# Involution: logits stored pixel by pixel, row maxima as reductions over contiguous taps, GpSimd's denominators copied by ScalarE, another order at the slot end

### What is the reference?

```python
feat = concatenate([x1[:, :, None] - unfold_patches(x2), subp], axis=1)
y = relu(bn_eval(feat, bn1_g, bn1_b, bn1_m, bn1_v))
y = conv1x1(y, cw1)
y = relu(bn_eval(y, bn2_g, bn2_b, bn2_m, bn2_v))
wgt = conv1x1(y, cw2, cb2)
wgt = softmax(wgt, axis=2)          # over the 49 taps
for i in range(7):
    for j in range(7):
        out = out + x3p[:, :, i:i + h, j:j + w] * wgt[:, :, 7 * i + j]   # 8 channels share one weight
```

### Which lines change?

The logits are stored with the seven taps of a kernel row innermost (`[pixel, tap]` in place of `[row, tap, column]`). The maximum over the taps was a running elementwise maximum of six instructions and a fold of three; it is now one reduction of seven neighbouring values per kernel row and one more over the seven results. ScalarE's store of the logits writes, and GpSimd's shift reads, with a stride of seven elements. The copies of the ten GpSimd taps' weights into the ninth plane move from GpSimd to ScalarE, with a semaphore of their own. At the slot end GpSimd does its last tap before its second early shift, and ScalarE the second exponential after the first weights and denominators. Three exponentials' places move, and two semaphores of the stage before are merged into one.

```diff
-EXP_NOW = {FOLD_AT + 1: 0, FOLD_AT + 2: 1}
-EXP_NEXT = {2: 2, 4: 3, 6: 4, 8: 5, 10: 6}
+EXP_FIRST_AT = FOLD_AT + 1
+EXP_NEXT = {2: 2, 4: 3, 6: 4, 7: 5, 9: 6}
...
-        lg = sb("lg", [P, K7, RW, K7, W])
+        lg = sb("lg", [P, K7, PW, K7])
...
-        run = sb("run", [P, RW, K7, W])
+        run = sb("run", [P, PW, K7])
...
                 if i == FREE_ROW and not b.early(1):
-                    pool.wait_ge(own_ready, 2 * OWN * b.n)
+                    pool.wait_ge(own_den, OWN * b.n)
+                    pool.wait_ge(own_ready, OWN * b.n)
+                l = lg[:, i].rearrange("p (h w) j -> p h j w", w=W)
                 m = mx[:].rearrange("p (h w) -> p h w", w=W).unsqueeze(2).broadcast_to([P, RW, K7, W])
-                pool.tensor_tensor(ex[:, i], lg[:, i], m, ALU.subtract).then_inc(shifted, 1)
+                pool.tensor_tensor(ex[:, i], l, m, ALU.subtract).then_inc(shifted, 1)
...
-                pool.tensor_copy(o[:, :, SHARE], w).then_inc(own_ready, 1)
...
                 if a:
                     shift(a, 0)
-                    shift(a, 1)
                 if b:
                     own(b, OWN - 1)
+                if a:
+                    shift(a, 1)
...
+            def own_denominators(b, k):
+                i, j = (ND + k) // K7, (ND + k) % K7
+                act.wait_ge(exped, b.q(i) + 1)
+                if k == 0 and not b.early(1):
+                    act.wait_ge(acc_done, b.n)
+                if k == 1 and not b.early(1):
+                    act.wait_ge(stored, 16 * RW * b.n)
+                if k >= 2:
+                    act.wait_ge(own_used, (OWN - 1) * b.n + k - 1)
+                act.activation(own_buf[k % 2][:, :, SHARE], ex[:, i, :, j, :], ACT.Copy).then_inc(own_den, 1)
...
-                    act.activation(lg[:, i, h:h + 2].rearrange("p h j w -> p h (j w)"), ps[:, k:k + 2, 0:CW],
-                                   ACT.Identity, bias=par[:, CB2:CB2 + 1]).then_inc(logit, 1)
+                    act.activation(lg[:, i, h * W:(h + 2) * W].rearrange("p (h w) j -> p h j w", w=W),
+                                   ps[:, k:k + 2, 0:CW].rearrange("p h (j w) -> p h j w", w=W), ACT.Identity, bias=par[:, CB2:CB2 + 1]).then_inc(logit, 1)
...
                     expo(a, 0)
-                    expo(a, 1)
...
-                    if a and u in EXP_NOW:
-                        expo(a, EXP_NOW[u])
+                    if a and u == EXP_FIRST_AT:
+                        expo(a, 0)
                     if a and u in FIRST_AT:
                         first(FIRST_AT.index(u))
+                    if b and u + 1 in OWN_AT:
+                        own_denominators(b, OWN_AT.index(u + 1))
                 if a:
                     weights(a, 0)
                     weights(a, 1)
                     denominators(a, 0)
+                    expo(a, 1)
...
                 def rowmax(i):
-                    if i == 0:
-                        return
                     v.wait_ge(logit, a.g(2 * i + 2))
-                    if i == 1 and b and not b.early(1):
+                    if i == 0 and b and not b.early(1):
                         v.wait_ge(divided, 2 * b.n)
-                    if i > 1:
-                        v.wait_ge(ranmax, NMAX * a.n + i - 1)
-                    v.tensor_tensor(run[:], lg[:, i], lg[:, 0] if i == 1 else run[:], ALU.max).then_inc(ranmax, 1)
+                    v.tensor_reduce(run[:, :, i], lg[:, i], AX.X, ALU.max).then_inc(ranmax, 1)
 
                 def fold():
-                    v.wait_ge(ranmax, NMAX * a.n + K7 - 1)
-                    v.tensor_tensor(run[:, :, 0:3], run[:, :, 0:3], run[:, :, 4:7], ALU.max).then_inc(ranmax, 1)
-                    v.wait_ge(ranmax, NMAX * a.n + K7)
-                    v.tensor_tensor(run[:, :, 0:2], run[:, :, 0:2], run[:, :, 2:4], ALU.max).then_inc(ranmax, 1)
-                    v.wait_ge(ranmax, NMAX * a.n + K7 + 1)
+                    v.wait_ge(ranmax, K7 * (a.n + 1))
                     if b:
                         v.wait_ge(shifted, K7 * a.n)
-                    v.tensor_tensor(mx[:].rearrange("p (h w) -> p h w", w=W), run[:, :, 0], run[:, :, 1], ALU.max).then_inc(maxed, 1)
+                    v.tensor_reduce(mx[:], run[:], AX.X, ALU.max).then_inc(maxed, 1)
...
                 def own(k):
-                    await_ge(own_ready, 2 * (OWN * b.n + k + 1))
+                    pe.wait_ge(own_den, OWN * b.n + k + 1)
+                    await_ge(own_ready, OWN * b.n + k + 1)
```

More of the change, by code:

```diff
@@ L97, in project_stage @@
         stored = [sem(f"stored{k}") for k in range(2)]
-        pf_out = sem("pf_out")
-        cwp_out = sem("cwp_out")
+        feat_out = sem("feat_out")
         x_v = x.rearrange("b (k p) s -> b k p s", p=P)
@@ L116, in position_features @@
                         sp.dma_start(pf_dram[2 * f + c].rearrange("i h x -> h i x"),
-                                     fparts[c * H:(c + 1) * H, f]).then_inc(pf_out, 16)
+                                     fparts[c * H:(c + 1) * H, f]).then_inc(feat_out, 16)
                 for w in range(3):
                     for f in range(3):
-                        sp.dma_start(cw1p18[w * 6 + f * 2:w * 6 + f * 2 + 2, :], cwparts[:, w, :]).then_inc(cwp_out, 16)
+                        sp.dma_start(cw1p18[w * 6 + f * 2:w * 6 + f * 2 + 2, :], cwparts[:, w, :]).then_inc(feat_out, 16)
             for b in range(B):
@@ L146, in _ @@
             sp.wait_ge(stored[1], 16 * (3 * (NBK // 2)))
-            sp.wait_ge(pf_out, 16 * 6)
-            sp.wait_ge(cwp_out, 16 * 9)
+            sp.wait_ge(feat_out, 16 * (6 + 9))
         @block.gpsimd
@@ L340 @@
 SCALE_AT = 1
-NMAX = K7 + 1
 class Blk:
@@ L390, in conv_stage @@
         cwp = sb("cwp32", [P, REL], BF16)
-        run = sb("run", [P, RW, K7, W])
+        run = sb("run", [P, PW, K7])
         mx = sb("mx", [P, PW])
-        den = run[:].rearrange("p h j w -> p (h j w)")[:, 0:B * W].rearrange("p (b w) -> p b w", w=W)
+        den = run[:].rearrange("p x i -> p (x i)")[:, 0:B * W].rearrange("p (b w) -> p b w", w=W)
         cw1 = sb("cw1bd", [P, REL])
@@ L425, in conv_stage @@
         passed = sem("passed")
+        own_den = sem("own_den")
         conv_v = conv_dram.rearrange("b c x -> (b c x)").rearrange("(l s b x) -> l (s b) x", s=SHARE, b=B, x=S)
```

### Where does the old version spend its time?

The page is one execution under the profiler, slowest core; times in us unless marked ns, Lnnn a source line. Parts: engine busy times, 40 slices in busy tenths (PEclk is TensorE's granted clock), DMA queues, the critical chain, the costliest instruction groups (busy, mean ns, idle before and its releaser), DMA issues. The chain is left out here.

```text
span 3855.3 us, 102021 instructions
## 1 busy us (share of the span) xinstructions
PE 3123.9 (81%) x42750; PEld 1554.9 (40%) x42750; DVE 2599.3 (67%) x2285; ACT 2021.6 (52%) x3476; POOL 1907.1 (49%) x976
## 2 busy tenths in 40 slices
PE   4767777888778777766999899989998999279897
PEld 1224444434334434323443344333434342257675
DVE  6259999999999999976555655565556553644412
ACT  1275556666666555523665466546664756342320
POOL 1269889988898898861330134012402240234332
PEclk9889999999989898887999999999999999689998
DMA  5611111112111111122011201220112010335443
GB/s 201 198 58 56 48 56 52 41 60 59 57 57 53 57 53 52 26 59 67 1 27 63 65 1 27 71 56 1 33 65 54 1 26 29 121 129 176 146 149 118
DMA packets 169451, 257.40 MB, mean 67 GB/s; under 512 B 81600, under 2 KB 128616, under 8 KB 165944
## 3 DMA queue, kind: packets, MB, share of 16 engines
q1 hardware_dynamic: 157120, 219.82, 18.9%
q0 software_dynamic: 11392, 31.02, 2.5%
q10 hardware_dynamic: 504, 0.05, 0.0%
HBM read 152.29 MB, written 79.27 MB: 60 GB/s over the span
## 5 line engine op out<-in xcount | busy, mean ns | idle before, releaser
L742 PE MATMUL ps<-prod,ident 32*32 32x504 f32 x17472 | 933.7, 645 | 257.4 <-issue 180.5
L679 DVE TENSOR_TENSOR prod<-ps,win 128x3584 f32<-128x3584 f32 x280 | 1054.4, 3790 | 95.9 <-PE ps L742 49.6
L1035 POOL TENSOR_TENSOR phk<-kv 128x768 f32<-128x768 f32 (+1 forms) x200 | 347.8, 1741 | 1088.8 <-ACT kv L1124 996.1
L742 PEld LDWEIGHTS ps<-prod,ident 32*32 32x32 f32 x17472 | 380.6, 108 | 466.4 <-issue 417.8
L1166 ACT ACTIVATE phq<-ps 128x896 f32<-128x896 f32 x448 | 384.1, 917 | 201.1 <-PE ps L1432 200.5
L457 POOL TENSOR_TENSOR y<-a1w,x2w 128x1568 f32<-128x1568 f32 x98 | 345.7, 3535 | 133.1 <-PE ps L723 116.3
L466 POOL TENSOR_TENSOR ex<-lg,mx 128x1568 f32<-128x1568 f32 x98 | 345.1, 3543 | 16.0 <-DVE mx L665 15.8
L1432 PE MATMUL ps<-qst,sel 96*128 96x448 bf16 x1120 | 292.1, 364 | 26.1 <-ACT phq L1166 7.4
L561 ACT ACTIVATE ps<-ex 128x448 f32<-128x448 f32 x280 | 148.4, 533 | 294.1 <-DVE prod L679 294.1
L1266 DVE TENSOR_TENSOR phk<-ps,kv 128x1280 f32<-128x1280 f32 (+1 forms) x200 | 295.6, 1481 | 2.6 <-ACT ps L1128 1.5
L483 POOL TENSOR_TENSOR own_a<-ex,win 128x1792 f32<-128x1792 f32 x70 | 262.3, 3747 | 43.8 <-issue 21.7
(11 more groups left out here) (259 smaller groups left out, 5364.4 us busy)
## 6 DMA issues: line engine op xcount, KB each, us to landing
win<-planes SPq DMA_DIRECT2D x14, 2480.0 KB, 8.7
pf<-pf_dram SPq DMA_DIRECT2D x392, 55.1 KB
qst<-qsp SPq DMA_DIRECT2D x96, 196.0 KB, 4.8
planes<-stage SPq DMA_DIRECT2D x7, 1984.0 KB, 7.1
xs<-in_x SPq DMA_DIRECT2D x8, 1568.0 KB, 21.8
conv_dram<-osb SPq DMA_DIRECT2D x56, 224.0 KB, 4.7
t<-in_x SPq DMA_DIRECT2D x28, 448.0 KB, 3.9
xn<-conv_dram SPq DMA_DIRECT2D x28, 448.0 KB, 6.6
```

What stands on the lines that cost most here:

```text
L679: v.tensor_tensor(o, w, xw, ALU.mult).then_inc(prod_ready, 1)
L742: mm = pe.matmul(ps[32 * h:32 * h + 32, 4 + r, 0:DENC], diag(ident, r), x[32 * r:32 * r + 32, h].rearrange("p s w -> p (s w)"), start=begi ...
L1035: pool.tensor_tensor(phk[j % 2][0:r, :, ROT_V * DH:FLIN].rearrange("p h (r i) -> p h r i", i=DH), ki.unsqueeze(2).broadcast_to([r, HPG, RO ...
```

### How fast was the old version?

| | |
|---|---|
| time, median of 3 runs | 3859.78 us (3855.97 to 3862.93) |
| the profiled execution | 3857.06 us, span 3855.3 us |
| tap products on VectorE, first to last start | 243.8 to 1703.0 us of the span |
| TensorE, VectorE, ScalarE, GpSimd busy, share of the span | 81%, 67%, 52%, 49% |
| mean granted TensorE clock | 0.924 of full speed |
| VectorE tap products, 280 | 1054.4 us, mean 3790 ns |
| GpSimd copies of its taps' weights, 140 in 14 blocks | 118.7 us |
| GpSimd shifts, 98 | 345.1 us, mean 3543 ns |

### Did it help?

Change in run time: +0.3%.

The changed kernel takes 3873.08 us (median of 22 runs, 3862.63 to 3880.3) against 3861.22 us for the kernel before on the same chips: ratio 1.003, 95% interval 1.0022 to 1.0037. It is slower by 0.3%, where 2% faster was forecast, and outside the range.

What follows compares the result with a forecast made beforehand. VectorE was taken to bound most of each 104 us slot, ScalarE its first 40 us. About 7 us from reductions plus the slot end make 10, less 4, so 6 us x 13 = 78 us: 3782 us, range 3730 to 3855.

Steps and rivals of the forecast that it cites:

- VectorE sets the pace over most of the slot, ScalarE in its first 40 us: Involution stage, slots of about 104 us: VectorE busy 97.7 us sets the pace; in the first 40 us ScalarE, busy 34.6.
- Eight reductions of 1.7 to 1.8 us free 7 us of VectorE per slot: VectorE in each slot: maxima and fold of 20.8 us become eight reductions of 14 us, freeing about 7 us.
- The slot end gives back most of a wait of 2.9 us: Slot end: first weights no longer wait for the second exponential, so most of VectorE's 2.9 us wait for them goes.
- GpSimd's strided shifts take 1 us more each, which the removed copies cancel: GpSimd per slot: seven shifts of 3.54 us take 1 us more each, cancelled by ten copies removed, 8.5 us.
- I take back about 4 us per slot for ScalarE's ten copies and TensorE: Per slot, about 4 of 10 us gained are lost to ScalarE's first part with ten more copies and to TensorE.
- 6 us x 13 slots: The 13 slots holding the new block's logits and the old block's taps each gain 6 us, 78 us together.
- The strongest way to the slower side, GpSimd's read costing as much as its padding copy: GpSimd's strided read at 4.4 ns per element: seven shifts take 48 us instead of 25, kernel about 3960 us; slower 0.17.

### Why was the prediction wrong?

The main cause, shown: ScalarE's store of the logits, which the change makes write with a stride of seven elements, went from 0.91 to 1.71 us, 14 times per block, on an engine with hardly any idle time while a slot makes its logits. With the order of that store's walk turned around so that the write is contiguous (and the read of the accumulator strided), and nothing else changed, the kernel took 3787.93 us instead of about 3873, 1.7% below the kernel before (ratio 0.9829, 0.9809 to 0.9849).

- *VectorE sets the pace over most of the slot, ScalarE in its first 40 us.* Only in part right. In the 40 us that the prediction read (900 to 940 us of the span), ScalarE was busy 34.6 us but VectorE 39.1, and the slot had begun about 15 us earlier. ScalarE did set the pace in its first six chunks, a round of 4.34 us each, and VectorE after them. So ScalarE had a little room in the rest of its stretch, and the longer store used it up: the round grew to 5.10 us, ScalarE, with the TensorE work that waits for its stores, now led over all 14 chunks (69.8 us instead of 65.4, and 64.8 with the contiguous write), and VectorE waited (185.5 us ahead of its products in all instead of 95.9).
- *Eight reductions of 1.7 to 1.8 us free 7 us of VectorE per slot.* Right: 1.78 us each, and maxima and folds of 296 us in 14 blocks became reductions of 199 us, 6.9 us per block. (In the slot that it read, the sum left out two small folds, 0.9 and 0.4 us.) Reading slow maxima (2.8 us for 1568 elements, 4.0 us for 448) as two-input operations waiting for GpSimd was right too: a maximum that began inside a GpSimd instruction ended 1.6 to 1.7 us after that one's end, one that met none took 1.77 us, and with the reductions in place and the copies put back on GpSimd, a copy took 378 ns where its groups had means of 1002 and 695 ns.
- *The slot end gives back most of a wait of 2.9 us.* Too large. Between 600 and 1500 us VectorE waited 21.1 us for ScalarE's weights before and 12.7 us after, about 1 us per slot. The first weights still wait for the first exponential, and that for a shift on GpSimd; in the same 900 us ScalarE's waits for shifts rose from 10.2 to 46.4 us, since the second shift now comes after GpSimd's last tap. No run undid the slot end alone, so what it is worth stays open; it isn't the cause of the loss, as the kernel with the contiguous write has it too.
- *GpSimd's strided shifts take 1 us more each, which the removed copies cancel.* Right: 0.81 us more, and GpSimd's busy time from 900 to 1004 us of the span went from 92.4 to 88.8 us. With contiguous shifts and the rest of the change in place the kernel gained 0.24%.
- *I take back about 4 us per slot for ScalarE's ten copies and TensorE.* This is the step that failed. The term held ScalarE's copies but not its store: GpSimd's read was priced for the stride, and ScalarE's write of the same tile, with the same stride, was left at its old time. 14 x 0.8 = 11 us of ScalarE per slot were missing. With a contiguous store and nothing else changed in the instructions the kernel showed their worth: 4.5 us less in each of the 13 shared slots (the rest of the 11 us came out of ScalarE's idle time, between 300 and 1500 us of the span 34.0 us per slot with the contiguous write and 28.5 with the strided one) and 17 us less in the first.
- *6 us x 13 slots.* The sum had no first slot. There nothing hides the store: TensorE and ScalarE pass two pairs of banks back and forth, and from GpSimd's first subtraction to VectorE's first product it went from 64.2 to 78.1 us. That alone is more than the measured loss of 11.9 us. By count the 14 stores are eleven of these microseconds; TensorE's clock fell with them (a mean of 0.70 of full speed from 200 to 240 us instead of 0.89, and back at 0.90 with the contiguous write), and its share was not separated.
- *The strongest way to the slower side, GpSimd's read costing as much as its padding copy.* The wrong engine: the stride hurt, but the writer and not the reader, and GpSimd's shift took 4.35 us and not the 7 us of that case.

Without the missing term the sum was near: 78 us were forecast, and the contiguous write gives 66 us (3854.29 to 3787.93). That is in part luck. Per slot 10 - 4 = 6 us were forecast and 5.3 measured (the 13 shared slots and the last one took 1390.0 us instead of 1459.2), but the slot end brought VectorE about 1 us of the nearly 3 it was given, and less than 4 had to be taken back.

How the parts stand, by runs that changed one thing each: the new layout alone, put into the old kernel, costs 2.2% (3939.0 us); reductions, copies and slot end together give 1.9% back; within the changed kernel the store's strided write costs 2% (ratio to the kernel before 1.003 with it, 0.983 without), the copies on ScalarE 0.5% (with them back on GpSimd the kernel took 3853.09 us) and the strided shifts 0.2%. These shares overlap and need not add up: the last two were measured with the strided write in place.

### What carries over to other kernels?

A change of layout has a writer and a reader on different engines: price every instruction that touches the tile, and first the one on the engine with the least idle time in its stretch. Read that stretch between two starts of the same instruction, slot by slot, and not from a window laid over it by hand. When one side must stride, look for an instruction that can walk in either order and let it stride on the side that costs nothing; here that was one line. And a software pipeline pays its longest engine once more in the slot that fills it, where nothing is hidden.

### What did the runs show of the hardware?

- ScalarE, 784 fp32 elements from the accumulator to SBUF: 0.913 us with a contiguous write and 1.71 us with a write every 28 bytes, 1.0 ns more per element; 0.913 us with the read of the accumulator every 224 bytes. The Trainium skill, "SBUF — State Buffer", the note on cachelines under "Door 1: The DMA port swizzle", says that SBUF has lines of 16 bytes, that an access which crosses to a new line pays, and that four fp32 elements are the stride that is still free. The write of 28 bytes agrees with that (every element on a new line, +0.8 us). The same note says that accumulator accesses which aren't contiguous slow down matmuls; it speaks of TensorE, and for ScalarE's read this case shows no cost (0.913 us either way).
- VectorE's reduction of 1568 fp32 elements in groups of seven: 1.78 us contiguous, 3.17 us with the seven 224 bytes apart, 0.9 ns more per element.
- GpSimd's subtraction of 1568 elements with one of two inputs at a stride of 28 bytes: 4.35 us against 3.54, 23% more. The Trainium skill, "GPSIMD Engine Reference", section "Performance pitfalls for Q7 kernels", gives 50% for reads whose step is over 8 bytes. The direction agrees; here, where only one of the two inputs has the stride, the measurement is half of it.
- The pull between VectorE and GpSimd shows on both sides. VectorE's maxima of two SBUF inputs took 1.77 to 5.25 us (mean 2.7) and 1.79 us in the first slot, and one that began inside a GpSimd instruction ended 1.6 to 1.7 us after the end of that instruction; without them GpSimd's subtraction went from 3.535 to 3.276 us (means). A reduction, which has one input, took 1.775 to 1.789 us in all 98 cases. That agrees with the Trainium skill, "GPSIMD Engine Reference", section "Key points", that the two share their SBUF interfaces and contend when a VectorE instruction has two SBUF inputs.
- TensorE's granted clock in the first slot, 200 to 240 us: a mean of 0.88 to 0.91 of full speed in four kernels with a contiguous store and 0.52 to 0.76 in four with the strided one, where TensorE waited about 2 us ahead of each chunk (1.3 to 1.5 us with a contiguous one). The 16 matmuls of one convolution took 0.89 us at the higher level and 1.56 us at the lower.
